# Token stages of a mixture-of-experts kernel: page tables built by VectorE, place tables by GpSimd, with two semaphores

## The diff under test

In the six hosting token stages GpSimd builds only the place tables. VectorE builds the page tables, eight at the end of each of the steps 6 to 9, behind the `sums` and `choose` of that step. The one semaphore of two counts becomes two of one count each, and TensorE waits for both. Expert stages keep VectorE as the builder of both tables.

```diff
-        built = signal("place_and_page_built", 2, 0)
+        place_built = signal("place_built", 1, 0)
+        page_built = signal("page_built", 1, 0)
...
             def build(ph, n):      # GpSimd
 
                 g, t, k = ph["r"] * INVERSE + n, n // 2, n % 2
-                width = inverse_width(ph)
                 gp.wait_ge(inverted.sem, inverted.freed(g, BUILT))
                 gp.tensor_scalar(place_one[n % BUILT], iota_f[:], placef[:, k, t:t + 1], None, ALU.is_equal)\
-                    .then_inc(built.sem, 1)
-                gp.tensor_scalar(page_one[n % BUILT][:, 0:width], iota_f[:, 0:width], pagef[:, k, t:t + 1],
-                                 token_f[:, t:t + 1], ALU.is_equal, ALU.mult).then_inc(built.sem, 1)
+                    .then_inc(place_built.sem, 1)
...
                     if 1 <= i <= PB:
                         choose(i - 1, (i - 1) % NS)
+                    if hosted and i >= PB - 2:
+                        for n in range(BUILT * (i - PB + 2), BUILT * (i - PB + 3)):
+                            build_page(ph["hosts"], n)
                 if hosted:
                     list_slots(ph["hosts"])
...
-            def build(ph, n):      # VectorE
+            def build_page(ph, n):
 
                 g, t, k = ph["r"] * INVERSE + n, n // 2, n % 2
                 width = inverse_width(ph)
                 dve.wait_ge(placed.sem, ph["r"] + 1)
                 dve.wait_ge(inverted.sem, inverted.freed(g, BUILT))
-                dve.tensor_scalar(place_one[n % BUILT], iota_f[:], placef[:, k, t:t + 1], None, ALU.is_equal)                    .then_inc(built.sem, 1)
                 dve.tensor_scalar(page_one[n % BUILT][:, 0:width], iota_f[:, 0:width], pagef[:, k, t:t + 1],
-                                  token_f[:, t:t + 1], ALU.is_equal, ALU.mult).then_inc(built.sem, 1)
+                                  token_f[:, t:t + 1], ALU.is_equal, ALU.mult).then_inc(page_built.sem, 1)
+
+            def build(ph, n):
+
+                t, k = n // 2, n % 2
+                build_page(ph, n)
+                dve.tensor_scalar(place_one[n % BUILT], iota_f[:], placef[:, k, t:t + 1], None, ALU.is_equal)\
+                    .then_inc(place_built.sem, 1)
...
                 for n in range(a, b):
-                    pe.wait_ge(built.sem, built.done(ph["r"] * INVERSE + n))
+                    pe.wait_ge(place_built.sem, place_built.done(ph["r"] * INVERSE + n))
+                    pe.wait_ge(page_built.sem, page_built.done(ph["r"] * INVERSE + n))
```

## What the kernel has to compute

```python
def _moe_forward(x, ...):
    logits = flat @ router_w.T
    topk_scores, topk_idx = jax.lax.top_k(logits + router_bias, TOPK)
    topk_scores = jax.nn.softmax(topk_scores, axis=-1)
    ...
    hidden = jax.nn.silu(gate_all) * up_all          # per expert
    down_all = jnp.einsum('nke,ked->nkd', hidden, down_proj)
    out = jnp.einsum('nk,nkd->nd', combine, down_all)
    sh_hidden = jax.nn.silu(flat @ sh_gate.T) * (flat @ sh_up.T)
    return (out + sh_hidden @ sh_down.T).reshape(Bb, Tt, D)

x = x + 0.5 * ffn(_layernorm(x))
x = x + attn(_layernorm(x))
x = x + 0.5 * ffn(_layernorm(x))
```

## Where the time went without the edit

| | |
|---|---|
| median of three runs | 2080.07 us (2078.3 to 2081.08) |
| the profiled execution | 2082.86 us, span 2081.1 us, mean granted clock of TensorE 0.81 |
| PE busy | 1563.9 us, 75% |
| DVE busy | 1172.1 us, 56% |
| POOL busy | 875.8 us, 42% |
| chain that ended last | PE 55%, POOL 17%, DVE 13%; line 731 on POOL alone 4% |
| L731 POOL, page tables | 192 instructions, 602 ns mean, 115.5 us |
| L729 POOL, place tables | 192 instructions, 599 and 600 ns mean, 57.6 us for each of the two tiles |
| PE (weight load and matmul) waiting for L731, in total | 55.8 + 47.3 us |
| granted clock, 127 to 133 us and 306 to 312 us | 1.00 and 0.69 |

### One profiled run, no edit

One profiled execution on the slowest core, in us unless ns is written; L12 is line 12 of the kernel. 1 busy time (PEld: TensorE's weight loads), 2 busy tenths in 40 slices (PEclk: granted clock), 3 DMA queues, 4 the chain that ended last, 5 costly groups with the idle time before them and its releaser, 6 DMA issues.

```text
span 2081.1 us, 36315 instructions
## 1 busy us (share of the span) xinstructions
PE 1563.9 (75%) x11418; PEld 1326.5 (64%) x11419; DVE 1172.1 (56%) x3549; ACT 600.6 (29%) x1233; POOL 875.8 (42%) x1108
## 2 busy tenths in 40 slices
PE   4797696999977869687786876879786546799540
PEld 4687685999955549455584555879664435689440
DVE  5767565755553656536655366645536547495332
ACT  2223122444432223222222222235422112144220
POOL 4452557566631200210064100676533652766655
PEclk9897788999986779677795777989876666899775
DMA  3631213557540212200122002245612442256555
GB/s 116 214 97 63 85 62 104 166 167 169 167 124 24 64 60 73 86 29 29 61 87 79 27 28 67 76 130 168 177 51 76 127 144 84 79 150 177 147 141 172
DMA packets 166004, 215.74 MB, mean 104 GB/s; under 512 B 18800, under 2 KB 143856, under 8 KB 165872
## 3 DMA queue, kind: packets, MB, share of 16 engines
q0 software_dynamic: 32256, 90.22, 16.5%
q1 hardware_dynamic: 87920, 79.74, 11.8%
q10 hardware_dynamic: 45696, 44.05, 6.2%
HBM read 119.56 MB, written 94.37 MB: 103 GB/s over the span
## 4 chain that ended last, share of the span: by engine, by line
PE 55%; POOL 17%; DVE 13%; issue 6%; DMA 5%; ACT 4%; ACTq 0%; DVEq 0%; POOLq 0%; SPq 0%
PE bank L1451 7%; PE bank L1440 7%; PE bank L1452 6%; PE bank L1453 6%; PE bank L1590 6%; POOL queries_high L731 4%; PE bank L1511 4%; DMA out<-normalised_rows 3%; PE bank L1773 2%; POOL normalised_rows L647 2%; POOL keys_low L729 2%; DVE score_maxima L1326 2%; POOL gathered_last_results L647 2%; PE bank L1847 2%; POOL keys_high L729 2%
## 5 line engine op out<-in xcount | busy, mean ns | idle before, releaser
L714 POOL DMA_INDIRECT rows_and_results<-normalised_by_token,rows_of_slots x336 | 319.7, 952 | 188.6 <-PE bank L1440 112.2
L647 POOL DMA_INDIRECT gathered_results<-slot_results,slot x128 | 122.4, 956 | 421.5 <-DVE combined_rows L1276 281.8
L1451 PE MATMUL bank<-expert_gate_up_high,rows_transposed_high 128*128 x672 | 207.5, 309 | 41.2 <-DVE hidden_work L1230 34.1
L729 POOL TENSOR_SCALAR keys_high<-iota,place_in_page_of_choice 128x128 fp32r<-128x128 f32 x96 | 57.6, 599 | 400.2 <-DVE place_in_page_of_choice L1161 343.8
L1222 DVE TENSOR_TENSOR rows_transposed_low<-bank,rows_transposed_high 128x512 fp32r<-128x512 f32 x168 | 116.0, 691 | 182.9 <-ACT rows_transposed_high L804 182.2
L1452 PE MATMUL bank<-expert_gate_up_low,rows_transposed_high 128*128 x672 | 190.9, 284 | 0.0
L1453 PE MATMUL bank<-expert_gate_up_high,rows_transposed_low 128*128 x672 | 190.9, 284 | 0.0
L1590 PE MATMUL bank<-expert_down,hidden_work 128*128 x672 | 178.6, 390 | 0.6
L1451 PE MATMUL bank<-rows_transposed_high,shared_gate_up_high 128*128 128x256 f32 x512 | 164.0, 320 | 0.0
L1451 PEld LDWEIGHTS bank<-expert_gate_up_high,rows_transposed_high 128*128 128x128 f32 x672 | 130.0, 193 | 48.0 <-issue 45.0
L1452 PE MATMUL bank<-rows_transposed_low,shared_gate_up_high 128*128 128x256 f32 x512 | 157.3, 307 | 0.0
(11 more groups left out here) (253 smaller groups left out, 4029.1 us busy)
## 6 DMA issues: line engine op xcount, KB each, us to landing
slot_results<-rows_and_results ACTq DMA_DIRECT2D x168, 256.0 KB, 2.2
partial_sums<-rows_and_results SPq DMA_DIRECT2D x96, 256.0 KB, 2.2
rows_and_results<-partial_sums SPq DMA_DIRECT2D x72, 256.0 KB, 3.9
normalised_by_token<-normalised_rows SPq DMA_DIRECT2D x64, 256.0 KB, 2.5
rows_and_results<-in_L_attn_hidden_states SPq DMA_DIRECT2D x32, 256.0 KB, 3.2
normalised_rows<-partial_sums POOLq DMA_DIRECT2D x24, 256.0 KB, 3.1
out<-normalised_rows POOLq DMA_DIRECT2D x24, 256.0 KB, 2.8
rows_and_results<-normalised_by_token,rows_of_slots POOLq DMA_INDIRECT x336
```

The source lines that it names most:

```text
L647: gp.indirect_dma_start(into[:, t, k, :], None, ys[part], bass.IndirectOffsetOnAxis(ap=slot[:, b, k, 2 * i + t:2 * i + t + 1], axis=0))\
L714: gp.indirect_dma_start(rows[:, i % NS, t, :], None, norm_d, bass.IndirectOffsetOnAxis(ap=listed[:, page:page + 1], axis=0))\
L729: gp.tensor_scalar(place_one[n % BUILT], iota_f[:], placef[:, k, t:t + 1], None, ALU.is_equal)\
L1451: pe.matmul(out_, lh, rh, start=first, stop=False)
```

## On the chip

Change in run time: +0.82%.

| | before | changed |
|---|---|---|
| median | 2081.1 us (2078.24 to 2082.72, 10 runs) | 2098.64 us (2092.82 to 2101.91, 9 runs) |
| ratio | | 1.0082, 95% interval 1.007 to 1.0094 |
| profiled span | 2081.1 us | 2093.8 us |
| POOL busy | 875.8 us | 765.9 us |
| DVE busy | 1172.1 us | 1215.2 us |

The change is 0.82% slower. GpSimd was relieved of 110 us of work, its share of the chain that ended last fell from 17% to 8%, and TensorE took its place. The rows that answer to the earlier trace rows are these: the timeline of DVE of the changed kernel, first hosting token stage.

A forecast was written before the change was run, and what follows sets the result against it. GpSimd's tables were taken to bound the kernel where the change acts. Giving back 9 us against 18 us of disturbance on VectorE summed to 9 us slower: 2089 us, range 2066 to 2120, slower at 0.55.

The forecast's parts named there:

- GpSimd is the bound that the change takes away: From step 6 on, GpSimd builds 24 table pairs at 1.09 us, 26.2 of 26.8 us; the change ends this bound.
- The new chain, TensorE waiting for VectorE behind sums and choose: Steps 6 to 8: TensorE's matmuls wait for VectorE's page tables, 3.25 us more a step; six stages give back 9 us.
- The clock: TensorE stands still about 3 us each step; its clock fell to 0.69 in one such stretch, now on the path.
- The two engines disturbing each other: VectorE's tables beside GpSimd's: 0.15 to 0.3 us for some six tables a step, 3 us a stage, 18 us.
- The strongest way to the other side: VectorE's page tables run undisturbed and closer together, giving 2068 us; faster by over 0.2% had chance 0.29.

## Review

### Why the prediction was right, and which of its steps missed

The forecast was slower, at 2089 us with a range of 2066 to 2120; 2098.64 us was measured, 0.82% above the kernel before.

What is called the stretch here is the part of each of the six hosting token stages that the change acts on, from the start of the sums of step 6 on VectorE (the addition of the down matmuls' result) to the start of the list of slots. It holds TensorE's 32 inverting matmuls (place table times page table), eight at the end of each step. The six stretches took 172.6 us before and take 195.9 us now. The cause in short: the change took GpSimd's tables off the path, and put on it TensorE's wait for VectorE's page tables, which stand behind sums and choose (the search for the best experts), and the slower clock that follows this wait. With the same page tables on VectorE at the head of the step the stretches take 109.9 us, and the kernel 0.9693 of its time before. Of the 86 us between, some 56 us are the wait and some 30 us the clock. The first was in the forecast; the second was not, and it is the main reason that the change is slower and not a little faster, as with the waits filled so that the clock held the stretches take 163.8 us and the kernel 0.9965 of its time before. Point by point:

**GpSimd is the bound that the change takes away: right.** Before, in the last four steps of a hosting token stage, GpSimd builds 24 pairs of tables at 1.09, 1.21 or 1.31 us a pair (48, 80 or 112 columns), and this fills 26.2 to 31.5 us of stretches of 26.8 to 32.4 us. In the changed kernel a round of eight place tables takes 4.70 us, and POOL's share of the chain that ended last falls from 17% to 8%.

The 1.09 us a pair was taken as the distance between starts, as the Trainium skill advises in Perfetto Trace Analysis, "GPSIMD Engine Instruction". The trace agrees, in a small way: a place and a page table of 48 columns are listed at 0.60 and 0.53 us, together 1.13 us, while one pair starts 1.09 us behind the other. For 112 columns the prediction added listed durations instead, 1.35 us a pair, where the starts are 1.31 us apart.

**The new chain, TensorE waiting for VectorE behind sums and choose: right, also in size.** The prediction gave the six stretches 162.7 us at full clock. With six otherwise useless matmuls in TensorE's wait in each of the steps 6 to 8, so that its clock did not fall, they measured 163.8 us, with 9.0 to 9.6 us from sums to sums where 9.3 and 8.9 us were forecast. Against 172.6 us before that gives back 8.8 us, where the prediction counted 9 us (its own terms add up to 9.5 us), and this kernel was indeed 0.35% faster than before (0.9965). The standstill is shorter than the 3 us that were forecast, 1.67 us ahead of the first inverting matmul, but the eight that follow are paced by the tables for another 1.9 us.

**The clock: named, and not priced. This is the step that failed.** The prediction said that TensorE would stand still for about 3 us a step and that the clock might fall on the path, and put no number into the sum. In the changed kernel TensorE waits 1.67 us for the first page table of a step and then runs eight small matmuls 0.22 to 0.25 us apart; behind this the granted clock fell to 0.50, 1.2 GHz, in 15 of the 18 such steps, for 3.4 to 6.8 us, once for longer, and gate and up then take 0.21 us a matmul in place of 0.11 us. Sums stand 10.7 to 13.0 us apart where the kernel with the added matmuls has 9.0 to 9.6 us. The stretches take 195.9 us with the waits as they are and 163.8 us with the waits filled. Of these 32 us some 30 are the clock's, and the kernel's time differs by 24 us. With the clock held the change was 0.35% faster than before; without, it is 0.82% slower. The clock had been low in these stretches before the change too (0.50 for about 52 us, against 71 us now), but GpSimd's tables then set their length. The Trainium skill, in TensorE: Matmul & The Clock Gate, "What's actually happening", says that a clock gate passes all pulses or half of them according to how busy TensorE has lately been. The trace agrees: only 1.00 and 0.50 are seen in undivided stretches, and work without use kept it at 1.00.

**The two engines disturbing each other: present, and much too large in the sum.** The prediction took a small VectorE instruction that stood 0.55 us beside GpSimd, where it takes 0.29 us alone, and made 3 us a stage of it, 18 us in all. The reading was too simple: in three places before the change this instruction took 0.55 us, starting just behind a place table of GpSimd and ending with it, and in three others it took 0.25 to 0.29 us though GpSimd was building a page table beside it. Measured, eight page tables of 48 columns take 1.81 us with GpSimd quiet, 1.9 to 2.0 us in the changed kernel, and 2.26 us beside GpSimd all the way, in the kernel with the tables at the head of the step, which is the fastest of all. In the changed kernel that is at most about 0.2 us a step, under 1 us a stage. So 18 us of disturbance stood in the sum in place of 30 us of clock. The two errors partly cancelled, and with what came back elsewhere (below) it is luck that the sum came within 10 us of the time.

**What came back elsewhere: not foreseen.** The six stretches are 23.3 us longer in the profile, the span only 12.7 us. (By the medians the kernel is 17.5 us slower; the profiled execution was one of the shorter ones.) The other 10.6 us came back outside. Part of it is seen: from the list of one stage to the first sums of the next went from 28.2 to 26.6 us and from 28.7 to 27.1 us in the two cases where token stages follow each other, at a mean granted clock of 0.60 and 0.59 before, 0.68 and 0.62 after. Before, these two stages ended with TensorE on a trickle of matmuls at 0.50; in the changed kernel they end at 1.00. Another 2.9 us lie between the list of the fifth hosting stage and the first sums of the sixth. The rest is spread in pieces of 1.3 us or less, and no run separates them.

**The strongest way to the other side, 2068 us with undisturbed tables: did not come, and named the wrong condition.** In the changed kernel the tables were nearly undisturbed already, and it was slower. What brings the time near this one is a clock that does not fall: the kernel with the added matmuls took 2069.91 us, beside 2077.67 us of the kernel before.

### What to carry to other kernels

When work is moved to an engine that has time, look at where it stands in that engine's order, and at what waits for it: the same eight instructions a step gave 0.82% slower behind sums and choose, 1.6% faster ahead of them, and 3.1% faster at the head of the step. A wait put into TensorE's steady stream has two prices, the time that it holds back what follows and the slower clock of the matmuls behind it; here they were some 56 and 30 us over six stages, and both belong in the sum. A low clock that costs nothing while another engine sets the pace starts to cost when that engine is relieved. Where a wait can't be removed, filling it with matmuls shows what the clock is worth, and here even paid.

### What the runs showed of the hardware that was not expected

Added work made the kernel faster: 108 matmuls of 256 columns over the six stages, whose result nothing reads, took 24 us off the time. A standstill of 1.67 us followed by eight matmuls at 0.22 to 0.25 us was followed by a clock of 0.50 in 15 of 18 cases. With the page tables one place earlier on VectorE, ahead of sums, where the standstill is gone and only the pace of 0.24 us is left, the clock still fell once in five of the six stages (0.61 over 4 us in the first) and not in the second, where the order of the work is the same. So the pace alone can go with a fallen clock too; why the second stage was spared is open. And the 0.55 us of one VectorE instruction beside a busy GpSimd did not carry over to a row of eight: beside GpSimd all the way these started 0.28 us apart on average, against 0.21 us with GpSimd quiet.
